# A graph network and an expert layer: the row gathers of GpSimd written out, their index columns read in place

## The chip, the cores and the metric

One core of a Trainium2 chip runs the whole program in one launch. The metric is the device time of that core in microseconds (us), from its first to its last instruction and a little around it. All times below are of that core.

## The reference

The computation is a graph layer and then an attention layer over a second graph with four small experts. Cut to what matters here:

```python
# stage 1: message passing, 6250 nodes, 106250 edges
h = relu(layernorm(x) @ Wp.T + bp)
agg = segment_sum(edge_weight[:, None] * (h ** 2)[src], dst)      # one row of 128 floats per edge
x = x + h @ W1.T + b1 + sqrt(agg) @ W2.T + b2
# stage 2: graph attention, 131072 edges and self loops, 4 heads of 4 features
a = layernorm(x) @ W_gat
e = leaky_relu(a_src[src] + a_dst[dst])
alpha = segment_softmax(e, dst)
scores = f(segment_sum(a[src] * alpha, dst))                     # per node, 4 numbers
# the two best of four experts are mixed
out = sum(gate[e] * (gelu(x @ W1[e] + b1[e]) @ W2[e] + b2[e]) for e in range(4))
x = x + out
```

Both stages read one row of a table for each edge: `hp_tab[src]` (128 floats) in stage 1, `src_tab[src]` (24 floats) in stage 2.

## The kernel before

**Stage 1.** The edges lie in GG = 104 groups of ET = 8 columns of 128 edges. For each column one indirect DMA of GpSimd (POOL) fetches 128 rows of `hp_tab` into `g_ring`, which has two slots of eight columns. VectorE (DVE) makes eight one-hot matrices for a group (`one_hots`, L1056), TensorE (PE) multiplies the eight fetched tiles by them (`aggregate`, L780), and VectorE adds the result to the aggregate (`add_window`, L1064). Between the groups VectorE works through the sort of the second graph's edges: a table `STEPS`, made by `plan_steps`, gives each of the first 84 groups a part of it, about 7 us by its own costs. GpSimd may write a slot again when the group two before has been multiplied (`mm_done`). In the listing and the profile an indirect DMA of GpSimd stands as an instruction of that engine (DMA_INDIRECT): the time in which it makes the descriptors. The tile names in the profile are those of the memory: `ring` holds `g_ring`, `g_cols` holds `srcT`, `big_h` holds the records of stage 2.

**The index columns.** The source numbers of all edges of stage 1 lie in `srcT`, those of stage 2 in `s_src`, one column per indirect DMA. The gathers run in loops, so a column's place depends on a register. Therefore `gather_pair` copies 16 columns (two groups) to `g_idx` (L457) and `gather_chunk` 32 columns to `f_idx` (L514), and the indirect DMAs (L462, L518) read their column from the copy at a fixed place. Behind each copy and each second wait stands `apart` (L302), a one-element product that gives the waiting something to hang on before the first DMA.

**Between the stages** GpSimd copies seven pieces of h (L494) and scatters 49 columns of logits (L500), whose indices it reads in place from `st_idx`.

**Stage 2.** The sorted edges lie in up to NCH = 32 chunks of CH = 32 columns; 25 of them hold edges in this run. GpSimd gathers a chunk into one of two slots of `rec_in`, when the chunk two before has been read (`in_free`). VectorE scans each chunk (`scan_chunk`, L1375 on), ScalarE (ACT) takes its exponentials (L640) between the activations of the experts, which TensorE computes at the same time. How many chunks there are is a value in memory, so each engine's loop has conditionals on it. After the last chunk GpSimd gathers 49 columns of records with indices in place from `e_idx` (L539), waiting first for all stores of records (`rec_st`), and VectorE ends with the gates and the mixing of the experts.

Of the kernel before, what the change touches and what calls it, by code (L numbers as in the profile page):

```python
# [16 lines left out]
I32 = mybir.dt.int32  # L17
# [5 lines left out]
P = 128  # L23
# [11 lines left out]
ET = 8  # L35
EGN = ET * P
GG = 104
# [5 lines left out]
CH = 32  # L43
NCH = FC // CH
# [26 lines left out]
def gnn_ffn(nc, x, gsrc, gdst, gw, WpT, bp, W1T, b1, W2T, b2, Wgat, att_src, att_dst, b_gat,  # L71
            ln_gamma, ln_beta, mW1, mb1, mW2, mb2, fsrc, fdst, out, debug):
    ctx = ExitStack()
    with ctx:
        def sb(name, shape, dt=F32):
            return ctx.enter_context(nc.sbuf_tensor(name, shape, dt))

        def sem(name):
            return ctx.enter_context(nc.semaphore(name))
# [6 lines left out]
        hp_tab = dram("hp_tab", (NP, P))  # L86
# [16 lines left out]
        def carve(whole, at, n):  # L103
# [117 lines left out]
        base_all = sb("base_all", [P, GG])  # L221
        far = sb("far", [1, 1], I32)
        far_cols = sb("far_cols", [P, 2, ET])
        g_idx = sb("g_idx", [P, 2, 2 * ET], I32)


        s_src = sb("s_src", [P, FC], I32)
# [2 lines left out]
        row_i = sb("row_i", [P, 2], I32)  # L230
        run = sb("run", [P, RW])
        pen = sb("pen", [P, FC])
        f_idx = sb("f_idx", [P, 2, CH], I32)
        first_idx = sb("first_idx", [P, 1], I32)
        cum = sb("cum", [P, 6, 64])
        has = sb("has", [P, NT])
# [28 lines left out]
        rel_rdy, ge_tp, ge_ev = sem("rel_rdy"), sem("ge_tp"), sem("ge_ev")  # L265
        far_idx, far_gath, far_oh, far_mm, far_add, agg_done = (sem("far_idx"), sem("far_gath"), sem("far_oh"),
                                                                sem("far_mm"), sem("far_add"), sem("agg_done"))
        idx_cp, oh_rdy, mm_done, add_done = sem("idx_cp"), sem("oh_rdy"), sem("mm_done"), sem("add_done")
        gath = [sem(f"gath{i}") for i in range(2)]
        key_rdy, key_tp = sem("key_rdy"), sem("key_tp")  # L270
        key_cp = sem("key_cp")
# [6 lines left out]
        sq_done, o_mm, x2_rdy, x2_out = sem("sq_done"), sem("o_mm"), sem("x2_rdy"), sem("x2_out")  # L278
        t2_done, t2_ev, g_mm, tab_rdy, tab_out = sem("t2_done"), sem("t2_ev"), sem("g_mm"), sem("tab_rdy"), sem("tab_out")
        zero_rdy, zero_out, a_scat, a_in, af_in = sem("zero_rdy"), sem("zero_out"), sem("a_scat"), sem("a_in"), sem("af_in")  # L280
        fidx_cp = sem("fidx_cp")
        feat_tp = sem("feat_tp")
        bias_in, ln_rs, h_cp, feat_ev = sem("bias_in"), sem("ln_rs"), sem("h_cp"), sem("feat_ev")
        fgath = [sem(f"fgath{i}") for i in range(2)]
# [144 lines left out]
        @block.gpsimd  # L429
        def _(pool):  # L430
            pool.memset(ident[:, :], 0.0).then_inc(pool_c, 1)
            pool.memset(lower[:, :], 1.0).then_inc(pool_c, 1)
            pool.iota(iota_i, [[1, P]], base=0, channel_multiplier=0).then_inc(pool_c, 1)
            pool.iota(part_i[:, :], [[0, 1]], base=0, channel_multiplier=1).then_inc(pool_c, 1)
            pool.wait_ge(pool_c, 4)
            pool.affine_select(out=ident[:, :], in_=ident[:, :], compare_op=ALU.not_equal, fill=1.0,
                               base=0, pattern=[[-1, P]], channel_multiplier=1).then_inc(pool_c, 1)

            pool.affine_select(out=lower[:, :], in_=lower[:, :], compare_op=ALU.is_gt, fill=0.0,
                               base=0, pattern=[[1, P]], channel_multiplier=-1).then_inc(pool_c, 1)  # L440

            pool.memset(aggT, 0.0).then_inc(clear, 1)
            pool.memset(tab[:, :, :], 1.0).then_inc(clear, 1)

            with pool.Fori(0, NG) as g:
                pool.wait_ge(h_ev, g + 1)
                pool.tensor_copy(hT[:, bass.ds(g * GN, GN)], h_now).then_inc(hT_cp, 1)

            def gather_pair(p, h, first):

                for s in range(2):
                    if not first:
                        pool.wait_ge(mm_done, 2 * p + s - 1)
                        if s == 1:
                            apart(pool, 4)
                    if s == 0:
                        pool.tensor_copy(g_idx[:, h, :], srcT[:, bass.ds(2 * p, 2), :].rearrange("p a j -> p (a j)")  # L457
                                         ).then_inc(idx_cp, 1)
                        pool.wait_ge(idx_cp, p + 1)
                        apart(pool)  # L460
                    for j in range(ET):
                        pool.indirect_dma_start(out=g_ring[:, s, j, :], out_offset=None, in_=hp_tab,  # L462
                                                in_offset=bass.IndirectOffsetOnAxis(
                                                    ap=g_idx[:, h, s * ET + j:s * ET + j + 1], axis=0)
                                                ).then_inc(gath[s], 16)

            pool.wait_ge(consts, 1)
            pool.wait_ge(cols_ev, 3)
            pool.wait_ge(ge_ev, 2)
            pool.wait_ge(hp_out, 16 * NG)  # L470
            gather_pair(0, 0, True)
            with pool.Fori(0, (GG // 2 - 2) // 2) as i:
                for k in (1, 2):
                    gather_pair(2 * i + k, k % 2, False)
            gather_pair(GG // 2 - 1, 1, False)


            with pool.If(pool.value_load(far[0:1, 0:1], min_val=0, max_val=1) > 0):
                pool.wait_ge(mm_done, GG)
                with pool.Fori(0, GG) as g:  # L480
                    pool.tensor_copy(g_idx[:, 0, 0:ET], srcT[:, bass.ds(g, 1), :].rearrange("p a j -> p (a j)")).then_inc(far_idx, 1)
                    pool.wait_ge(far_idx, g + 1)
                    apart(pool)
                    for j in range(ET):
                        pool.indirect_dma_start(out=g_ring[:, 0, j, :], out_offset=None, in_=hp_tab,
                                                in_offset=bass.IndirectOffsetOnAxis(ap=g_idx[:, 0, j:j + 1], axis=0)
                                                ).then_inc(far_gath, 16)
                    pool.wait_ge(far_mm, (g + 1) * NT)
                    apart(pool, 4)


            def copy_h(g):
                after(pool, o_mm, g)
                pool.tensor_copy(h_now2, hT[:, bass.ds(g * GN, GN)]).then_inc(h_cp, 1)  # L494

            def scatter_logits(g):

                pool.wait_ge(tab_rdy, g + 1)
                for t in range(g * GT, (g + 1) * GT):
                    pool.indirect_dma_start(out=adst_edge, out_offset=bass.IndirectOffsetOnAxis(ap=st_idx[:, t:t + 1], axis=0),  # L500
                                            in_=adst[:, t, :], in_offset=None).then_inc(a_scat, 16)

            pool.wait_ge(agg_done, 1)
            pool.wait_ge(sorted_s, 1)
            pool.wait_ge(zero_out, 48)
            for g in range(NG):
                copy_h(g)
                if g >= 3:
                    scatter_logits(g - 3)
            for g in range(NG - 3, NG):  # L510
                scatter_logits(g)

            def gather_chunk(c, s):
                pool.tensor_copy(f_idx[:, s, :], s_src[:, bass.ds(c * CH, CH)]).then_inc(fidx_cp, 1)  # L514
                pool.wait_ge(fidx_cp, c + 1)
                apart(pool)
                for j in range(CH):
                    pool.indirect_dma_start(out=rec_in[:, s, j, :], out_offset=None, in_=src_tab,  # L518
                                            in_offset=bass.IndirectOffsetOnAxis(ap=f_idx[:, s, j:j + 1], axis=0)
                                            ).then_inc(fgath[s], 16)  # L520

            pool.wait_ge(tab_out, 32 * NG)

            pool.indirect_dma_start(out=a_first[:, :], out_offset=None, in_=adst_tab,
                                    in_offset=bass.IndirectOffsetOnAxis(ap=first_idx[:, :], axis=0)).then_inc(af_in, 16)
            for c in range(2):
                gather_chunk(c, c)
            chunks = pool.value_load(row_i[0:1, 0:1], min_val=2, max_val=NCH)
            with pool.Fori(1, NCH // 2) as i:
                for s in range(2):  # L530
                    with pool.If(chunks > 2 * i + s):
                        pool.wait_ge(in_free, 2 * i + s - 1)
                        gather_chunk(2 * i + s, s)


            pool.wait_ge(rec_st[0], 16 * (NCH // 2 + 1))
            pool.wait_ge(rec_st[1], 16 * (NCH // 2 + 1))
            for t in range(NT):
                pool.indirect_dma_start(out=node_r[:, t, :], out_offset=None, in_=rec_tab,  # L539
                                        in_offset=bass.IndirectOffsetOnAxis(ap=e_idx[:, t:t + 1], axis=0)  # L540
                                        ).then_inc(r_in[0 if t < YT * YS else 1], 16)
                if t == NT // 4:
                    pool.wait_ge(c_rdy, 1)
                    pool.indirect_dma_start(out=carry_tab, out_offset=bass.IndirectOffsetOnAxis(ap=carry_idx[:, :], axis=0),
                                            in_=carried[:, 0:CR], in_offset=None).then_inc(c_scat, 16)
# [1079 lines left out]
```

## Time and profile before

| | |
|---|---|
| median of 3 runs | 2558.38 us (2554.13 to 2559.96) |
| the profiled execution: its own time | 2558.08 us |
| its span, first to last instruction | 2556.3 us |
| gathers of stage 1 on GpSimd (832) | 94.0 to 1226.9 us |
| gathers of stage 2 on GpSimd (800) | 1359.1 to 2377.2 us |
| from the last gather of stage 2 to the end | 179.1 us |

The span is measured inside the profiled execution; 1.8 us lie around it. Times in the rows below count from the span's start. "issue" in a row is idle time of an engine in which it waited for nothing that the profile shows. A name with a small q (POOLq) is that engine's sequencer.

### The profile page before, as it was taken

Reading aid. Unit: us, or ns where it says so; the run is one execution under the profiler, and the core shown is the slowest. Engines: PE = TensorE matmul, PEld = TensorE weight load, DVE = VectorE, ACT = ScalarE, POOL = GpSimd, SP = SyncE. Lnnn points to the kernel's source line nnn. Section 1 sums busy time; section 2 is a strip of 40 time slices with the busy share of each in tenths; the row PEclk is TensorE's granted clock in tenths of the full one; section 3 lists DMA queues with packets and bytes.
Section 4 is the critical chain, followed back from the end, with each engine's and each line's share of the span. In section 5 each row is a group of like instructions: output and inputs, shape, how many; then the busy total and the mean of one; then the engine's idle time right before and its main releaser. Section 6 shows DMA issues by size and latency. Waiting matters only on the chain.

```text
span 2556.3 us, 23237 instructions
## 1 busy us (share of the span) xinstructions
PE 1432.4 (56%) x6355; PEld 1022.2 (40%) x6355; DVE 1170.7 (46%) x3143; ACT 349.8 (14%) x531; POOL 1779.5 (70%) x1963
## 2 busy tenths in 40 slices
PE   4432443343445443333686999999957878776000
PEld 3332333333444443333553656565534545443000
DVE  7577576657888884322353221212122121211398
ACT  2100000000000000000241332323222222212000
POOL 1578777777777777777357777777777777777530
PEclk9756665655666665556798999999978989888555
DMA  7221111111212211111133222222222212222665
GB/s 212 61 89 46 47 48 47 48 46 56 54 53 54 60 52 43 49 51 50 43 81 107 51 45 51 51 45 51 45 51 45 51 22 45 51 45 51 198 232 207
DMA packets 144747, 174.50 MB, mean 68 GB/s; under 512 B 61166, under 2 KB 113656, under 8 KB 144563
## 3 DMA queue, kind: packets, MB, share of 16 engines
q0 software_dynamic: 55424, 65.19, 12.0%
q1 hardware_dynamic: 76327, 76.53, 9.5%
q10 hardware_dynamic: 12940, 32.09, 3.7%
q8 instruction: 28, 0.46, 0.1%
q14 instruction: 28, 0.23, 0.0%
HBM read 114.90 MB, written 59.31 MB: 68 GB/s over the span
## 4 chain that ended last, share of the span: by engine, by line
POOL 38%; issue 28%; PE 16%; DVE 13%; DMA 1%; DVEq 1%; SPq 1%; ACT 1%; POOLq 0%; ACTq 0%
POOL big_h L518 29%; PE ps L780 9%; POOL ring L462 7%; DVE big_x L1543 2%; DVE big_t L1129 2%; DVE ring L1056 1%; DVE big_t L1130 1%; PE ps L796 1%; PE ps L842 1%; PE ps L747 1%; PE ps L843 1%; PE ps L859 1%; PE ps L788 1%; DVEq L1061 1%; SPq L321 1%
## 5 line engine op out<-in xcount | busy, mean ns | idle before, releaser
L462 POOL DMA_INDIRECT ring<-hp_tab,g_idx x832 | 841.9, 1012 | 246.0 <-issue 229.0
L518 POOL DMA_INDIRECT big_h<-src_tab,f_idx x800 | 766.6, 958 | 239.7 <-issue 236.2
L780 PE MATMUL ps<-ring 128*128 128x128 f32 x1664 | 382.6, 423 | 707.1 <-issue 512.8
L780 PEld LDWEIGHTS ps<-ring 128*128 128x128 f32 x1664 | 358.3, 327 | 727.2 <-issue 678.1
L897 PE MATMUL ps<-big_t,big_x 128*128 (+1 forms) x896 | 383.2, 585 | 145.7 <-ACT big_x L646 126.1
L909 PE MATMUL ps<-big_x 128*112 128x256 f32 x1792 | 440.2, 389 | 10.6 <-ACT big_x L646 10.6
L1375 DVE TENSOR_TENSOR big_h<-big_h 128x128 f32<-128x128 f32 x25 | 7.3, 292 | 797.4 <-DMA big_h<-src_tab,f_idx 797.4
L909 PEld LDWEIGHTS ps<-big_x 128*112 128x112 f32 x1792 | 304.1, 177 | 104.9 <-issue 21.2
L897 PEld LDWEIGHTS ps<-big_t,big_x 128*128 128x128 f32 x896 | 179.4, 206 | 317.4 <-issue 222.2
L1056 DVE TENSOR_SCALAR ring<-iota_row,g_cols 128x128 f32<-128x128 f32 x832 | 226.5, 365 | 5.4 <-PE ps L747 3.4
L603 ACT ACTIVATE hp_sb<-big_h 128x896 f32 (+1 forms) x7 | 6.7, 954 | 1172.1 <-DVE scrap L1285 1145.7
L1064 DVE TENSOR_TENSOR big_h<-big_h,ps 128x128 f32 x104 | 30.0, 289 | 294.7 <-PE ps L780 267.1
L646 ACT ACTIVATE big_x<-ps,b1m 128x448 f32<-128x448 f32 x224 | 134.2, 635 | 140.9 <-PE ps L897 139.6
L1158 DVE TENSOR_TENSOR big_t<-ps,big_t 128x2048 bf16<-128x2048 f32 x64 | 145.8, 2278 | 0.0
L663 ACT ACTIVATE ring<-ps 112x512 f32<-112x512 f32 x112 | 61.0, 601 | 293.0 <-PE ps L911 293.0
L1392 DVE TENSOR_TENSOR_SCAN big_h<-big_h,run 128x32 f32<-128x32 f32 x500 | 100.6, 286 | 0.9
L1161 DVE TENSOR_TENSOR big_t<-ps,big_t 128x1024 bf16<-128x1024 f32 x64 | 77.5, 1211 | 0.0
L911 PE MATMUL ps<-big_x,ones_bf 3*112 3x256 bf16 x224 | 69.9, 312 | 0.0
L539 POOL DMA_INDIRECT big_h<-rec_tab,e_idx x49 | 47.4, 967 | 29.7 <-DVE big_h L1408 15.1
L1123 DVE TENSOR_TENSOR big_t<-big_t 128x256 f32<-128x256 f32 x180 | 65.1, 423 | 1.2
L500 POOL DMA_INDIRECT adst_edge<-adst,st_idx x49 | 49.7, 1014 | 21.9 <-issue 13.4
L1543 DVE SCALAR_TENSOR_TENSOR big_x<-big_t,big_h,big_x 128x256 f32 (+1 forms) x148 | 61.6, 480 | 3.6 <-DVE big_x L1543 0.9
(288 smaller groups left out, 1134.3 us busy)
## 6 DMA issues: line engine op xcount, KB each, us to landing
y_tab<-ring ACTq DMA_DIRECT2D x14, 1792.0 KB, 7.6
big_t<-y_tab SPq DMA_DIRECT2D x9, 2048.0 KB, 10.2
ring<-hp_tab,g_idx POOLq DMA_INDIRECT x832
big_h<-src_tab,f_idx POOLq DMA_INDIRECT x800, 2.4
rec_tab<-big_h SPq DMA_DIRECT2D x25, 384.0 KB
big_x<-x SPq DMA_DIRECT2D x7, 896.0 KB, 11.5
x_tab<-big_x SPq DMA_DIRECT2D x7, 896.0 KB
big_x<-x_tab SPq DMA_DIRECT2D x1, 6272.0 KB, 22.4
```

What stands on the lines that cost most here:

```text
L462: pool.indirect_dma_start(out=g_ring[:, s, j, :], out_offset=None, in_=hp_tab, in_offset=bass.IndirectOffsetOnAxis(ap=g_idx[:, h, s * ET + ...
L518: pool.indirect_dma_start(out=rec_in[:, s, j, :], out_offset=None, in_=src_tab, in_offset=bass.IndirectOffsetOnAxis(ap=f_idx[:, s, j:j + 1 ...
L646: nc.scalar.activation(hid[:, e % 2, f, :], ps[:, f, 0:MB], ACT.Gelu, bias=b1m[:, e * FB + f:e * FB + f + 1]).then_inc(gelu_done, 1)
L780: mm = nc.tensor.matmul(ps[:, s, 0:P], g_ring[:, s, j, :], oh_ring[:, s, j, :], start=(j == 0), stop=(j == ET - 1))
L897: mm = nc.tensor.matmul(ps[:, f, 0:MB], w1m[:, e, k, f * P:(f + 1) * P], xn2T[:, k, bass.ds(b * MB, MB)], start=(k == 0), stop=(k == KD - 1))
L909: nc.tensor.matmul(at, hid[:, e % 2, f, q * MQ:(q + 1) * MQ], w2m[:, e, f, :], start=(f == 0), stop=False)
L911: nc.tensor.matmul(at, ones_bf[:, :], b2_parts[:, e, :], start=False, stop=True).then_inc(dn_mm, 1)
L1056: op = V.tensor_scalar(oh_ring[:, s, j, :], iota_row[:, :], at[0], at[1], ALU.is_equal, ALU.mult)
L1158: V.tensor_tensor(oh_lo[:, c % 2], bc(iota_ps.unsqueeze(1), [P, HIST_CH, P]), bc(lo_bf[:, cols].unsqueeze(2), [P, HIST_CH, P]), ALU.is_equ ...
L1161: V.tensor_tensor(oh_hi[:, c % 2], bc(iota_ps[:, 0:64].unsqueeze(1), [P, HIST_CH, 64]), bc(hi_bf[:, cols].unsqueeze(2), [P, HIST_CH, 64]), ...
L1392: op = V.tensor_tensor_scan(rec_out[:, s, :, n], dq[:, 0, :, h], vals[:, :, h, k], run[:, n:n + 1], ALU.mult, ALU.add)
L1543: ops.append(V.scalar_tensor_tensor(out=acc, in0=y_in[s][:, k, e, :], scalar=gate, in1=acc, op0=ALU.mult, op1=ALU.add))
```

## The change

All 104 groups of stage 1 are written out, one after the other, and each indirect DMA reads its column of `srcT` in place; the copy to `g_idx` and every `apart` in this part are gone. The wait for `mm_done` has a constant and stands on the group's first indirect DMA. In stage 2 the 30 chunks after the first two are written out, each behind its own conditional on the number of chunks, and read `s_src` in place; the copy to `f_idx` and its `apart` are gone, and the wait for `in_free` has a constant too. `g_idx` stays for the rarely taken branch for far edges, smaller. The semaphores of the two copies go. No other engine's program changes.

```diff
-            def gather_pair(p, h, first):
-
-                for s in range(2):
-                    if not first:
-                        pool.wait_ge(mm_done, 2 * p + s - 1)
-                        if s == 1:
-                            apart(pool, 4)
-                    if s == 0:
-                        pool.tensor_copy(g_idx[:, h, :], srcT[:, bass.ds(2 * p, 2), :].rearrange("p a j -> p (a j)")
-                                         ).then_inc(idx_cp, 1)
-                        pool.wait_ge(idx_cp, p + 1)
-                        apart(pool)
-                    for j in range(ET):
-                        pool.indirect_dma_start(out=g_ring[:, s, j, :], out_offset=None, in_=hp_tab,
-                                                in_offset=bass.IndirectOffsetOnAxis(
-                                                    ap=g_idx[:, h, s * ET + j:s * ET + j + 1], axis=0)
-                                                ).then_inc(gath[s], 16)
+            def gather_group(g):
+
+                if g >= 2:
+                    pool.wait_ge(mm_done, g - 1)
+                for j in range(ET):
+                    pool.indirect_dma_start(out=g_ring[:, g % 2, j, :], out_offset=None, in_=hp_tab,
+                                            in_offset=bass.IndirectOffsetOnAxis(ap=srcT[:, g, j:j + 1], axis=0)
+                                            ).then_inc(gath[g % 2], 16)
...
-            gather_pair(0, 0, True)
-            with pool.Fori(0, (GG // 2 - 2) // 2) as i:
-                for k in (1, 2):
-                    gather_pair(2 * i + k, k % 2, False)
-            gather_pair(GG // 2 - 1, 1, False)
+            for g in range(GG):
+                gather_group(g)
...
             def gather_chunk(c, s):
-                pool.tensor_copy(f_idx[:, s, :], s_src[:, bass.ds(c * CH, CH)]).then_inc(fidx_cp, 1)
-                pool.wait_ge(fidx_cp, c + 1)
-                apart(pool)
                 for j in range(CH):
                     pool.indirect_dma_start(out=rec_in[:, s, j, :], out_offset=None, in_=src_tab,
-                                            in_offset=bass.IndirectOffsetOnAxis(ap=f_idx[:, s, j:j + 1], axis=0)
+                                            in_offset=bass.IndirectOffsetOnAxis(ap=s_src[:, c * CH + j:c * CH + j + 1], axis=0)
                                             ).then_inc(fgath[s], 16)
...
-            with pool.Fori(1, NCH // 2) as i:
-                for s in range(2):
-                    with pool.If(chunks > 2 * i + s):
-                        pool.wait_ge(in_free, 2 * i + s - 1)
-                        gather_chunk(2 * i + s, s)
+            for c in range(2, NCH):
+                with pool.If(chunks > c):
+                    pool.wait_ge(in_free, c - 1)
+                    gather_chunk(c, c % 2)
```

This is GpSimd's program before, where the loop over the pairs of groups begins; one pass of it holds two pairs (ISA and REGISTER_ALU rows work out a wait's value in a register):

```order
L472 ISA
L457 ISA
L457 COPY g_idx<-g_cols 128x16
L459 REGISTER_ALU
L302 TENSOR_TENSOR scrap<-ones 128x1
L462 DMA ring<-hp_tab,g_idx 128x128 x8
L302 TENSOR_TENSOR scrap<-ones 128x1
L462 DMA ring<-hp_tab,g_idx 128x128 x8
```

And this is the same place after the change, between the end of the loop that copies h (L443 in the changed file) and the conditional on far edges:

```order
L445 COPY big_h<-big_t 128x896
L443 REGISTER_ALU
L443 COMPARE_AND_BRANCH
L452 DMA ring<-hp_tab,g_cols 128x128 x832
L464 TENSOR_LOAD far
L464 ISA x2
L464 COMPARE_AND_BRANCH
```

All 832 indirect DMAs of stage 1 now stand in a row with nothing between them, and read `g_cols` instead of `g_idx`. The second place is the loop over the chunks of stage 2, before:

```order
L531 COMPARE_AND_BRANCH
L532 REGISTER_ALU
L514 ISA
L514 COPY f_idx<-s_src 128x32
L515 REGISTER_ALU
L302 TENSOR_TENSOR scrap<-ones 128x1
L518 DMA big_h<-src_tab,f_idx 128x24 x32
L531 UNCONDITIONAL_BRANCH
```

The same place after the change, with the first two of the thirty conditionals:

```order
L513 COMPARE_AND_BRANCH
L501 DMA big_h<-src_tab,s_src 128x24 x32
L513 UNCONDITIONAL_BRANCH
L513 COMPARE_AND_BRANCH
L501 DMA big_h<-src_tab,s_src 128x24 x32
```

Each chunk keeps its two branches, and everything between the first branch and the chunk's DMAs is gone.

## Rows read from the trace of the kernel before

**Rows 1.** The page: span, and the chain that ended last by engine
```profile
span 2556.3 us, 23237 instructions
...
POOL 38%; issue 28%; PE 16%; DVE 13%; DMA 1%; DVEq 1%; SPq 1%; ACT 1%; POOLq 0%; ACTq 0%
```

**Rows 2.** Groups on POOL: busy us, mean ns | idle us before, releasers
```profile
L462 POOL DMA_INDIRECT ring<-hp_tab,g_idx x832 | 841.9, 1012 | 246.0 <-issue 229.0 <-PE ps L780 8.5
L518 POOL DMA_INDIRECT big_h<-src_tab,f_idx x800 | 766.6, 958 | 239.7 <-issue 236.2
...
L302 POOL TENSOR_TENSOR scrap<-ones 128x1 f32<-128x1 f32 x128 | 32.2, 251 | 7.1
L457 POOL COPY g_idx<-g_cols 128x16 int32 x50 | 12.9, 259 | 0.2
```

**Rows 3.** Waits of POOL: us in total, times, longest us
```profile
POOL big_h L518 <- issue: 236.2, 775, 0.3
POOL ring L462 <- issue: 229.0, 744, 1.8
...
POOL big_h L539 <- DVE big_h L1408: 15.1, 1, 15.1
POOL big_h L539 <- issue: 14.6, 48, 0.3
...
POOL ring L462 <- PE ps L780: 8.5, 28, 0.3
```

**Rows 4.** Line L462: ns min/median/max, first and last start
```profile
L462 POOL DMA_INDIRECT ring<-hp_tab,g_idx x832: 938/945/2655, 94.0 to 1226.0; - x167
```

**Rows 5.** Timeline of POOL, 1174 to 1188: start, us, [idle before]
```profile
1175.74 0.21 POOL L302 TENSOR_TENSOR scrap<-ones 128x1 f32<-128x1 f32 x1
1176.10 0.98 POOL L462 DMA_INDIRECT ring<-hp_tab,g_idx  x1 [0.15 <-issue]
1177.39 0.95 POOL L462 DMA_INDIRECT ring<-hp_tab,g_idx  x1 [0.31 <-issue]
...
1185.83 0.21 POOL L457 COPY g_idx<-g_cols 128x16 int32 x1
1186.12 0.19 POOL L302 TENSOR_TENSOR scrap<-ones 128x1 f32<-128x1 f32 x1
1186.45 0.99 POOL L462 DMA_INDIRECT ring<-hp_tab,g_idx  x1
```

**Rows 6.** The same view at 254, while VectorE sorts
```profile
254.18 0.56 POOL L457 COPY g_idx<-g_cols 128x16 int32 x1
254.82 0.65 POOL L302 TENSOR_TENSOR scrap<-ones 128x1 f32<-128x1 f32 x1
```

**Rows 7.** The same view in stage 2, at the last chunk
```profile
2336.70 0.23 POOL L514 COPY f_idx<-s_src 128x32 int32 x1
2337.01 0.19 POOL L302 TENSOR_TENSOR scrap<-ones 128x1 f32<-128x1 f32 x1
2337.34 0.99 POOL L518 DMA_INDIRECT big_h<-src_tab,f_idx  x1
```

**Rows 8.** The same view: an indirect DMA with a wait of its own
```profile
1357.46 0.99 POOL L524 DMA_INDIRECT a_first<-adst_tab,first_idx  x1 [0.31 <-issue]
```

**Rows 9.** The chain in order of time, before the first gather after stage 2
```profile
2391.56 0.74 issue
```

**Rows 10.** Timeline of POOL: a stop inside a group of stage 1
```profile
1167.19 0.94 POOL L462 DMA_INDIRECT ring<-hp_tab,g_idx  x1 [1.76 <-issue]
```

**Rows 11.** Timeline of PE: one group's matmuls
```profile
1177.38 3.63 PE L780 MATMUL ps<-ring 128*128 128x128 f32 x16 [8.00 <-DMA ring<-hp_tab,g_idx]
```

**Rows 12.** Waits of the other engines in stage 2
```profile
DVE big_h L1375 <- DMA big_h<-src_tab,f_idx: 797.4, 25, 32.8
...
ACT big_h L640 <- DVE big_h L1384: 333.1, 24, 33.3
```

**Rows 13.** Line L514, sequencer: ns min/median/max, first and last start
```profile
L514 POOLq FUSED_REGOPS  x23: 46/46/57, 1429.6 to 2322.3; - x23
```

More of the change, by code:

```diff
@@ L223, in gnn_ffn @@
         far_cols = sb("far_cols", [P, 2, ET])
-        g_idx = sb("g_idx", [P, 2, 2 * ET], I32)
+        g_idx = sb("g_idx", [P, ET], I32)
         s_src = sb("s_src", [P, FC], I32)
@@ L232, in gnn_ffn @@
         pen = sb("pen", [P, FC])
-        f_idx = sb("f_idx", [P, 2, CH], I32)
         first_idx = sb("first_idx", [P, 1], I32)
@@ L267, in gnn_ffn @@
                                                                 sem("far_mm"), sem("far_add"), sem("agg_done"))
-        idx_cp, oh_rdy, mm_done, add_done = sem("idx_cp"), sem("oh_rdy"), sem("mm_done"), sem("add_done")
+        oh_rdy, mm_done, add_done = sem("oh_rdy"), sem("mm_done"), sem("add_done")
         gath = [sem(f"gath{i}") for i in range(2)]
@@ L280, in gnn_ffn @@
         zero_rdy, zero_out, a_scat, a_in, af_in = sem("zero_rdy"), sem("zero_out"), sem("a_scat"), sem("a_in"), sem("af_in")
-        fidx_cp = sem("fidx_cp")
         feat_tp = sem("feat_tp")
@@ L480, in _ @@
                 with pool.Fori(0, GG) as g:
-                    pool.tensor_copy(g_idx[:, 0, 0:ET], srcT[:, bass.ds(g, 1), :].rearrange("p a j -> p (a j)")).then_inc(far_idx, 1)
+                    pool.tensor_copy(g_idx[:, :], srcT[:, bass.ds(g, 1), :].rearrange("p a j -> p (a j)")).then_inc(far_idx, 1)
                     pool.wait_ge(far_idx, g + 1)
@@ L485, in _ @@
                         pool.indirect_dma_start(out=g_ring[:, 0, j, :], out_offset=None, in_=hp_tab,
-                                                in_offset=bass.IndirectOffsetOnAxis(ap=g_idx[:, 0, j:j + 1], axis=0)
+                                                in_offset=bass.IndirectOffsetOnAxis(ap=g_idx[:, j:j + 1], axis=0)
                                                 ).then_inc(far_gath, 16)
```

## The prediction

> **What bounds the kernel now.** I read the page first, then GpSimd's groups and waits, then its timeline at the seams between groups, and last the waits of the other engines.
>
> The chain that ended last [rows 1] is 38% POOL and 28% "issue". "Issue" is idle time with no cause shown, so the reader should ask whose it is. GpSimd's waits [rows 3] answer: 236.2 us of it stand before L518 and 229.0 us before L462, in pieces of 0.3 us. One such piece stands before nearly every indirect DMA: 236.2 / 775 = 0.305 us. It belongs to the DMA like its own 0.945 us [rows 4]; together the pace is one DMA in 1.25 us. The 832 and 800 gathers [rows 2] last from 94.0 to 1226.9 and from 1359.1 to 2377.2, 84% of the span, with no wait for another engine to speak of: L462 waited for PE 28 times, at most 0.3 us each [rows 3], which is that same piece under another name.
>
> The other engines follow. In stage 2 VectorE waited 797.4 us for gathered chunks, and ScalarE 333.1 us for VectorE [rows 12]. In stage 1 a group's matmuls begin when its last gather has landed, and take 3.63 us [rows 11]. They end at 1181.0; the gather that may overwrite that slot starts at 1186.45 [rows 5]. So `mm_done` is 5.4 us early. What is taken off GpSimd's path is taken off the end, one for one, as long as those 5.4 us and VectorE's idle time are not used up.
>
> **The change part by part.** *Seams inside a pair* (51). In the quiet part of stage 1 [rows 5] the one-element product starts as the DMA before it ends, and the next DMA starts 1176.10 - 1175.74 = 0.36 us later. With nothing between, it is 0.305. Saved: 51 x 0.055 = 2.8 us.
>
> *Seams between pairs* (51). Copy, product and start: 1186.45 - 1185.83 = 0.62 us instead of 0.305. Saved: 51 x 0.315 = 16.1 us.
>
> *The first DMA behind a product* takes 0.98 to 0.99 us [rows 5], the plain one 0.945 [rows 4]. If that goes too: 102 x 0.043 = 4.4 us. Low sum for stage 1, at quiet prices: 23.3 us, and 0.7 for the copy and product before the very first gather, 24.0.
>
> *The same under load.* While VectorE sorts, the copy took 0.56 instead of 0.21 and the product 0.65 instead of 0.19 [rows 6]. So there is more to save, unless the DMA that takes their place is held up as they were. The upper bound comes from the groups [rows 2]. Beside the DMAs' own 841.9 us, stage 1 spent 246.0 idle before them, 13.4 in 52 copies (the row has 50 of them with 12.9), and in products 39.3 less stage 2's 25 x 0.27 = 6.7, so 32.6: 292.0 us in all. After the change there remain 831 x 0.305 = 253.5, and the stops of the next paragraph, 8.7: 262.2. Saved: 29.8, with the shorter first DMAs 34.2 us. Nothing says which of 24.0 and 34.2, since the DMAs are stretched under load too (mean 1012 against 945 ns) [rows 2, 4]. I take the middle: **29 us**.
>
> *Stops.* Seven times in stage 1, once in exactly 112 gathers, GpSimd stood 1.6 to 1.8 us inside a group (the first one 0.6); one of them is the row [rows 10]. A loop's pass has 32 gathers, and 112 is no multiple of that, so I leave them where they are. Were they the loop's, all that they have over 0.30 us each, 8.7 us, would go too.
>
> *Stage 2.* A seam is 2337.34 - 2336.70 = 0.64 us [rows 7] instead of 0.305, and the DMA behind it 0.99 instead of 0.945: 25 x (0.335 + 0.045) = **9.5 us**. VectorE is nearly idle here, so load changes little.
>
> *Reading the index column in place.* The trace has an example: the 49 gathers L539 read `e_idx` in place in straight code, with 14.6 / 48 = 0.304 us before each [rows 3]. Their table and row size are those of stage 2. I take nothing.
>
> *Branches and register work.* They were hidden and stay so. The last register operation ahead of a chunk's wait ran at 2322.3 [rows 13], the copy that it belongs to at 2336.70 [rows 7]: the sequencer was 14.4 us ahead, eleven DMAs. Cost: nothing. If that cover were gone, 30 chunks with two short branches each would show. After the last chunk seven conditionals are skipped; behind them GpSimd waits 15.1 us for VectorE anyway [rows 3].
>
> *The wait on the DMA itself.* 102 waits for `mm_done` and 23 for `in_free` now stand directly on an indirect DMA. Where such a wait is long over, the trace shows one: `a_first` waits for `tab_out` and starts 0.31 us after the DMA before it [rows 8]. Cost: nothing; the other bound is the first rival.
>
> Sum: 29 + 9.5 = 38.5 us. Against the profiled execution's own time: 2558.1 - 38.5 = 2519.6, **2520 us**. That execution is 0.3 us from the median of the runs, so nothing is added.
>
> Who is late next? Nobody, I think. A group's period shrinks by 0.28 us, and `mm_done` stays 5 us early. In stage 2 a chunk comes 0.4 us sooner to a VectorE that waits 32 us for each [rows 12]. The tail's 179 us follow the last gather.
>
> One rule of the Trainium skill speaks of code like this ("Runtime: NRT & Kernel Launch", section "Instruction fetch mechanics"): prefetch of code is sequential, and a taken branch that leaves the window of two pages makes the engine wait for a page. By that rule the 832 written-out DMAs are harmless, and only the thirty jumps over and out of chunk bodies could cost. No row before shows such a wait on GpSimd in stage 2, where the longest "issue" is 0.3 us [rows 3]; the sum takes nothing for it.
>
> **The rivals.**
>
> *The wait holds the DMA up (slower).* The first gather after stage 2 began 0.74 us after its release [rows 9]. There the engine had been idle. If an indirect DMA with a wait of its own always needed that, 125 x (0.74 - 0.305) = 54.4 us would be added: 2558.1 - 38.5 + 54.4 = 2574 us. It decides from 38.5 / 125 = 0.31 us per wait on. For it: only one row speaks against it [rows 8]. 5%.
>
> *The written-out code starves GpSimd (slower).* The price of a stop is 1.76 - 0.30 = 1.46 us [rows 10]. One for each of 30 conditionals is 43.8 us, which gives 2563 us. It decides from 1.3 us per conditional on. Against it: a lead of 14.4 us would have to be used up first. The skill's rule in the same section would put such stops at jumps that leave the window. 4%.
>
> *The load follows.* What the copies suffered from VectorE, the DMAs now suffer, and the first DMA of a group stays at 0.99: 18.9 in stage 1, 8.4 in stage 2, 0.7 at the start give 2530 us. For it: the DMAs are stretched by 67 ns each already. 28%.
>
> *The stops go with the loop, and the full price with them:* 34.2 + 8.7 + 9.5 = 52.4 gives 2506 us. 8%.
>
> *Another engine paces.* VectorE in the sort or ScalarE between chunks takes up what GpSimd gives; then stage 2's part alone arrives, 2549 us, or nothing. Against it: the 5.4 us, and the waits in stage 2 [rows 12]. 5%, of which 3 end within 0.2%.
>
> **How the numbers follow.** The forecast, 2515 to 2526 us, has 50%. With the rivals' 28, 8, 5, 5 and 4 that is all. The range from 2508 to 2537 holds the forecast, the load rival and part of the stops rival, about 8 in 10. A measurement of this kernel tells 0.2% (5 us) from no change. Faster by more: 50 + 28 + 8 + 2 = 88%. Within: 3%. Slower: 5 + 4 = 9%.
>
> **What the changed profile would show.** Between any two gathers of a stage 0.30 us, at the seams too; a gap of 0.74 there is the first rival, gaps over 1 us at chunk heads the second. L452's busy time at 842 less 4 or so confirms the price of load; near 850 it is the load rival. The span of stage 1's gathers should be 1132.9 - 29 = 1104 us, that of stage 2's 1018.1 - 9.5 = 1008.6. Stops of 1.7 us every 112 gathers should still stand. The prediction is wrong if the gathers' own mean moves: 10 ns on each of 1632 are 16 us.

## The result and the profile after

The changed kernel takes 2523.52 us (median of 4 runs, 2520.42 to 2524.73) where the kernel before takes 2559.17 us (4 runs). The ratio is 0.986, with a 95% interval from 0.984 to 0.988: 35.7 us faster, against 38.5 us forecast and a time of 2520 us in a range from 2508 to 2537.

The page of the changed kernel, to be laid beside [rows 1] and [rows 2]. L452 is now the gather of stage 1, L501 that of stage 2:

```profile
span 2520.6 us, 22712 instructions
...
POOL 65%; issue 22%; DVE 5%; PE 5%; DMA 1%; SPq 1%; ACT 1%; DVEq 0%; POOLq 0%; ACTq 0%
...
L452 POOL DMA_INDIRECT ring<-hp_tab,g_cols x832 | 842.7, 1013 | 270.6 <-issue 265.6
L501 POOL DMA_INDIRECT big_h<-src_tab,s_src x800 | 766.9, 959 | 243.8 <-issue 243.8
```

The chain now runs over GpSimd for 65% of the span. That says only that the links between seams are unbroken, since copies and products no longer interrupt the row of DMAs; the bound is the same. The columns to read are the busy times: 841.9 before and 842.7 after in stage 1, 766.6 and 766.9 in stage 2. In sum nothing was saved inside the gathers (what hides behind that sum comes below). All of the net saving lies between them.

The waits, beside [rows 3], with times and the longest:

```profile
POOL ring L452 <- issue: 265.6, 831, 2.1
POOL big_h L501 <- issue: 243.8, 800, 0.3
...
POOL big_h L521 <- DVE big_h L1390: 15.1, 1, 15.1
```

Every one of the 831 and 800 intervals now belongs to "issue", and in stage 2 the longest is 0.3 us, at the conditionals too. No wait for PE or for VectorE has taken the place of the copies. The seams themselves, in GpSimd's timeline at the first gather of group 103, which carries a wait of its own, and at that of chunk 24, behind a conditional and a wait (answering to [rows 5] and [rows 7]):

```profile
1192.38 0.94 POOL L452 DMA_INDIRECT ring<-hp_tab,g_cols  x1 [0.30 <-issue]
...
2301.73 0.94 POOL L501 DMA_INDIRECT big_h<-src_tab,s_src  x1 [0.30 <-issue]
```

Both are gathers like any other: 0.30 us idle, then 0.94 us. TensorE's timeline shows what is left of the cover that [rows 11] showed:

```profile
1183.82 3.78 PE L762 MATMUL ps<-ring 128*128 128x128 f32 x16 [6.33 <-DMA ring<-hp_tab,g_cols]
```

The matmuls of group 101 end at 1187.6, and the gather that may overwrite their slot starts at 1192.38: 4.8 us early, after 5.4 before.

From the first and last gathers of each stage, one row of each kernel run in this study. The first two columns are the median of the runs and the profiled execution's span; the others are parts of that span, in us:

| kernel | median | span | stage 1 | between | stage 2 | stops in stage 1 |
|---|---|---|---|---|---|---|
| before | 2559.17 | 2556.3 | 1132.9 | 132.2 | 1018.1 | 0.6, six of 1.6 to 1.8 |
| the change | 2523.52 | 2520.6 | 1108.3 | 129.1 | 1010.5 | seven of 2.0 to 2.2 |
| stage 1 alone | 2532.15 | 2529.7 | 1109.7 | 129.4 | 1017.2 | seven of 2.0 to 2.3 |
| stage 2 alone | 2551.89 | 2544.7 | 1130.4 | 131.9 | 1009.3 | 0.7, six of 1.7 to 1.9 |
| written out, copies kept | 2559.56 | 2554.4 | 1132.9 | 132.1 | 1016.6 | 0.6, six of 1.7 to 1.9 |
| a product on each wait | 2538.35 | 2534.1 | 1114.1 | 134.0 | 1013.1 | 1.3, six of 2.0 to 2.1 |
| work at the stops | 2526.05 | 2525.0 | 1110.1 | 132.0 | 1009.0 | six of 1.4 to 1.5 |
| work off the stops | 2530.27 | 2531.5 | 1113.9 | 134.4 | 1010.1 | seven of 2.0 to 2.1 |
| work before the stops | 2528.50 | 2530.1 | 1115.1 | 132.6 | 1009.2 | seven of 2.0 to 2.1 |
| half rows | 2525.62 | 2523.9 | 1108.0 | 132.3 | 1011.0 | seven of 1.9 to 2.1 |
| before, no sort | 2508.56 | 2506.2 | 1086.4 | 130.8 | 1016.5 | seven of 1.6 to 1.8 |
| the change, no sort | 2479.24 | 2479.7 | 1063.0 | 134.1 | 1009.3 | seven of 2.0 to 2.2 |

A stop is an interval of over 0.5 us between two gathers. The same code of stage 1 stands in two pairs of rows (before and stage 2 alone, the change and stage 1 alone) and differs by 2.5 and 1.4 us, which is how well one profile tells a stage.

The variants were timed in three sets, each beside the kernel before, whose median was 2559.76 us beside the first four, 2556.14 beside the three with added work and the one with half rows, and 2560.34 beside the two without the sort. The ratios below are to these, so medians of different sets are not to be subtracted from each other to the microsecond.

So the span's 35.7 us are: stage 1 24.6 and its start 0.2, stage 2 7.6, between the stages 3.1, the tail 0.1.

### The profile page after: what moved, and what is told of

Its sections match the earlier page's. It is cut to its first block, busy times and chain, and to the rows that moved or that the text cites. A ratio compares the mean times of both kernels' runs of the same rounds, so it can differ in the third digit from the quotient of the medians.

```text
span 2520.6 us, 22712 instructions
## 1 busy us (share of the span) xinstructions
PE 1437.1 (57%) x6355; PEld 1026.0 (41%) x6355; DVE 1168.5 (46%) x3143; ACT 349.6 (14%) x531; POOL 1729.4 (69%) x1758
## 4 chain that ended last, share of the span: by engine, by line
POOL 65%; issue 22%; DVE 5%; PE 5%; DMA 1%; SPq 1%; ACT 1%; DVEq 0%; POOLq 0%; ACTq 0%
POOL ring L452 33%; POOL big_h L501 30%; DVE big_x L1525 2%; PE ps L824 1%; PE ps L729 1%; PE ps L825 1%; PE ps L841 1%; SPq L319 1%; POOL big_h L521 0%; PE ps L835 0%; PE ps L719 0%; DMA big_h<-carry_tab 0%; POOL adst_edge L486 0%; ACT big_t L603 0%; DVE big_t L1009 0%
## 5 line engine op out<-in xcount | busy, mean ns | idle before, releaser
L452 POOL DMA_INDIRECT ring<-hp_tab,g_cols x832 | 842.7, 1013 | 270.6 <-issue 265.6
L501 POOL DMA_INDIRECT big_h<-src_tab,s_src x800 | 766.9, 959 | 243.8 <-issue 243.8
L628 ACT ACTIVATE big_x<-ps,b1m 128x448 f32<-128x448 f32 x224 | 134.1, 634 | 139.5 <-PE ps L879 138.6
```

What stands on the lines that cost most here:

```text
L452: pool.indirect_dma_start(out=g_ring[:, g % 2, j, :], out_offset=None, in_=hp_tab, in_offset=bass.IndirectOffsetOnAxis(ap=srcT[:, g, j:j + ...
L628: nc.scalar.activation(hid[:, e % 2, f, :], ps[:, f, 0:MB], ACT.Gelu, bias=b1m[:, e * FB + f:e * FB + f + 1]).then_inc(gelu_done, 1)
```

## The experiments

**Each stage by itself.** The first kernel has the changed code of stage 1 and the old loop and copies of stage 2, the second the reverse.

```diff
-            gather_pair(0, 0, True)
-            with pool.Fori(0, (GG // 2 - 2) // 2) as i:
...
+            for g in range(GG):
+                gather_group(g)
```

> Stage 1's gathers written out and read in place, stage 2 as before. If what went was the copies and products at the seams, one for one: 25 us faster than before (ratio 0.990), gathers of stage 1 in 1108 us as in the whole change, those of stage 2 in 1018 us as before, and the seven stops in stage 1 at 2.1 us. If the two stages help each other, or the time between them shrank for stage 2's sake: 22 us or less. If the written-out form brought something beyond the seams: more than 27 us.

Measured: 27.6 us faster, ratio 0.9893 (0.9868 to 0.9918). Stage 1 took 1109.7 us, stage 2 1017.2, the stops 2.0 to 2.3 us.

> Stage 2's chunks written out and read in place, stage 1 as before. Seams alone: 8 us faster (ratio 0.997), gathers of stage 2 in 1010.5 us, of stage 1 in 1133 us with stops of 1.7 us. The 3 us that went between the stages (132.2 to 129.1 us) then show in this run or in the one with stage 1 alone, or in neither if they are scatter. If conditionals in written-out code cost something, the gaps at chunk heads exceed 0.31 us.

Measured: 7.9 us faster, ratio 0.9971 (0.996 to 0.9982). The two add up to 35.5 us, the whole change's gain within 0.2. The 3 us between the stages went with stage 1's code, not with stage 2's.

**Written out, copies kept.** Both stages are written out, with every copy and product where it was. The registers' work and the loops' branches go, and nothing else.

```diff
             gather_pair(0, 0, True)
-            with pool.Fori(0, (GG // 2 - 2) // 2) as i:
-                for k in (1, 2):
-                    gather_pair(2 * i + k, k % 2, False)
-            gather_pair(GG // 2 - 1, 1, False)
+            for p in range(1, GG // 2):
+                gather_pair(p, p % 2, False)
```

> Both stages written out, but with each copy of index columns and each one-element product kept. If the seams' instructions are the whole gain: as before within 3 us (2556 to 2562), stops at 1.7 us. If the register work and the loops' branches had a part in the gain: 5 us or more faster than before. If written-out code lengthens the stops: stops at 2.1 us and 3 us slower than before.

Measured: 2559.56 us, ratio 1.0 (0.9991 to 1.001), the stops at 1.7 to 1.9 us. Writing the loops out is worth nothing by itself and costs nothing. It is what allows the copies to go. This also settles the rival of the starving engine. Only GpSimd's program changed, and one queue of instructions carried more, as the pages' rows of it show, first before, then after the change (packets, MB, share):

```profile
q14 instruction: 28, 0.23, 0.0%
```

```profile
q14 instruction: 41, 0.34, 0.0%
```

Thirteen packets of 8 KB more, and no interval of GpSimd in stage 2 over 0.3 us: no wait for code shows. For the 1664 DMAs that the written-out program has more, they are 64 bytes each. By the Trainium skill ("Runtime: NRT & Kernel Launch", section "Instruction fetch mechanics") sequential code is prefetched, and a taken jump out of a window of two pages of 256 instructions waits for its page. The trace agrees for the first half. No run here tries the second: a jump over a chunk skips 32 DMAs, about 2 KB by the 64 bytes (an estimate), which is well inside that window.

**A product on each wait.** The whole change, with each wait moved from the gather to a one-element product ahead of it.

```diff
                 if g >= 2:
                     pool.wait_ge(mm_done, g - 1)
+                    product(pool)
...
                     pool.wait_ge(in_free, c - 1)
+                    product(pool)
```

> The whole change, but each wait (102 for the slots of stage 1, 23 for those of stage 2) stands on a one-element product ahead of the group's first DMA. If a wait on an indirect DMA that is long over costs nothing: 102 x (0.06 + 0.04) + 23 x (0.06 + 0.04) = 12 us slower than the whole change, about 2535. If the DMA is held up by a wait of its own: no slower than the whole change, or faster.

Measured: 2538.35 us, ratio to before 0.9924 (0.9899 to 0.995), 14.8 us slower than the whole change. The stages give 5.7 + 2.6 = 8.3 of it, the stretch between them, which has no such product, 5.0. So the 12 us expected of the products were 8.3, and the shortfall lies in stage 1: 10.2 expected, 5.7 measured, while the gathers' busy time there fell from 842.7 to 835.4 us. The products took over a part of the gathers' load. A seam in its timeline:

```profile
1167.37 0.21 POOL L300 TENSOR_TENSOR spare<-ones 128x1 f32<-128x1 f32 x1
1167.73 0.98 POOL L459 DMA_INDIRECT ring<-hp_tab,g_cols  x1 [0.15 <-issue]
1169.01 0.94 POOL L459 DMA_INDIRECT ring<-hp_tab,g_cols  x1 [0.30 <-issue]
```

0.36 us from the gather before to the gather after, which then takes 0.98: the prices of [rows 5]. An indirect DMA with an elapsed wait of its own is cheaper than one behind a product, so the 0.74 us of [rows 9] belong to an engine that really waited. The first rival is out.

**Work at, away from and ahead of the stops.** The stops grew from 1.7 to 2.1 us, which I had not expected. They fall behind the first gather of groups 14, 28 ... 98. If a stop ends at a time that GpSimd does not set by its own work just before, then the stop shrinks by as much as that work takes. Three kernels put five products ahead of the first gather of seven groups: of those groups, of the groups half way between (7, 21 ...), and of the groups before them (13, 27 ...). The condition has `g % 14 == 7` and `g % 14 == 13` in the other two.

```diff
                 for j in range(ET):
+                    if j == 0 and g >= 7 and g % 14 == 0:
+                        for _ in range(5):
+                            product(pool)
```

> The whole change, with five one-element products ahead of the first gather of groups 14, 28, ... 98, the groups in whose second gather the seven stops fall. The five take about 1.2 us more than a bare seam. If a stop ends at a time that GpSimd's own work does not set, as the longer stops after the change suggest: stops of 0.9 instead of 2.1 us, and no change of the time, 2523 us. If a stop is a job of fixed length: stops stay at 2.1 us, 8 us slower, 2531 us.

> The same five products, ahead of groups 7, 21, ... 91, half way between the stops. Both theories of the stop: stops of 2.1 us; products 7 x 1.2 us = 8 us slower than the whole change, 2531 us. It measures what the work costs away from a stop.

> The same five products, ahead of groups 13, 27, ... 97, one group (10 us) before each stop. If the end of a stop is set by something that began more than 10 us earlier: free as at the stops, 2523 us, stops of 0.9 us. If it is set by the last gathers before it (what they move must land first): stops of 2.1 us and 2531 us.

The work was smaller than expected, since a product starts 0.14 us after the one before it and takes 0.19: 0.93 us from gather to gather instead of 0.305, and 0.04 on the gather behind, 0.66 us in all. This is one of these stops in the changed kernel (the first gather of group 28, and the second behind the stop):

```profile
406.80 0.95 POOL L452 DMA_INDIRECT ring<-hp_tab,g_cols  x1 [0.31 <-issue]
409.80 1.08 POOL L452 DMA_INDIRECT ring<-hp_tab,g_cols  x1 [2.06 <-issue]
```

The same with the work at the stop:

```profile
406.44 0.94 POOL L461 DMA_INDIRECT ring<-hp_tab,g_cols  x1 [0.30 <-issue]
407.40 0.76 POOL L300 TENSOR_TENSOR spare<-ones 128x1 f32<-128x1 f32 x5
408.31 0.98 POOL L461 DMA_INDIRECT ring<-hp_tab,g_cols  x1 [0.15 <-issue]
410.69 1.70 POOL L461 DMA_INDIRECT ring<-hp_tab,g_cols  x1 [1.40 <-issue]
```

And with the work one group earlier, at another stop:

```profile
1136.59 0.76 POOL L300 TENSOR_TENSOR spare<-ones 128x1 f32<-128x1 f32 x5
1137.50 0.98 POOL L461 DMA_INDIRECT ring<-hp_tab,g_cols  x1
...
1147.52 0.94 POOL L461 DMA_INDIRECT ring<-hp_tab,g_cols  x1 [0.30 <-issue]
1150.53 0.94 POOL L461 DMA_INDIRECT ring<-hp_tab,g_cols  x1 [2.07 <-issue]
```

The stop shrinks by 0.66 us, all that the work took, when the work stands right ahead of it, and by nothing when it stands eight gathers earlier. Stage 1 took 1110.1 us with work at the stops, and 1113.9 and 1115.1 with the same work elsewhere. In the seventh case, group 14 under VectorE's load, the five products took 2.48 us and no stop was left. So a stop ends at a time that is counted from something between the start of the group before and the start of its own. The traces say from what: in all twelve kernels, at all 83 stops, the gather behind the stop starts 3.19 to 3.49 us after the end of the 112th gather (or its multiple), the last one of the group before. From the start of the gather right before the stop it is 1.9 to 3.2 us, from the end of the 110th 5.7 to 6.9: both vary more. What GpSimd does in those 3.3 us, say a copy, a product and one gather, costs nothing there. It is not a wait for bytes: in the changed kernel's last stop, from 1141.45 to 1143.54 us, the last packet of GpSimd's queue ended at 1142.63. The whole kernels' times (2526.05, 2530.27, 2528.50; intervals of the ratios 0.9864 to 0.9897, 0.9875 to 0.9908, 0.9874 to 0.9907) don't tell the three apart. Nor did work at the stops leave the time at the 2523 us expected: stage 1 took 1.8 us more than in the changed kernel, about what one profile tells, and the stretch between the stages 2.9 more. The verdict rests on the stops.

**Half rows.** Each gather of stage 1 fetches 64 instead of 128 floats. The table is taken as twice as many rows of half the length, and the indices stay, so these are half rows from the first half of the table and not those of the edges' sources. The other half of the slots is zero. The aggregate is wrong by both; the number of rows per gather stays.

```diff
+            pool.memset(g_ring[:, :, :, P // 2:P], 0.0).then_inc(half_clr, 1)
...
-                    pool.indirect_dma_start(out=g_ring[:, g % 2, j, :], out_offset=None, in_=hp_tab,
+                    pool.indirect_dma_start(out=g_ring[:, g % 2, j, 0:P // 2], out_offset=None,
+                                            in_=hp_tab.rearrange("n (a f) -> (n a) f", a=2),
```

> The whole change, but each gather of stage 1 fetches 64 instead of 128 floats per row, with the other half of the slots set to zero once, so the aggregate is not the reference's. If the stops count gathers (or descriptors): seven stops at the same gathers, 114, 226 and so on. If they count bytes: at every second of these, three of them. If they are waits for landing: shorter ones. GpSimd's pace of 1.25 us per gather stays.

Measured in one run: 2525.62 us, the stops at gathers 114, 226 ... 786 as ever, 1.9 to 2.1 us long. They count gathers, not bytes, and they hardly depend on how much the gathers move.

**Without the sort.** Both kernels without 152 of the 153 compare stages of the sort and the transposes between them, VectorE's heaviest work beside the gathers of stage 1 (its busy time falls from 1170.7 to 943.4 us); the edges of stage 2 stay unsorted.

```diff
-    for k, j in STAGES:
+    for k, j in STAGES[-1:]:
```

> The kernel before with 152 of the sort's 153 compare stages (and their transposes) left out, so the edges of stage 2 are not sorted and its output is not the reference's; all else runs. It takes VectorE's heaviest work away from beside the gathers of stage 1. If that work stretches GpSimd: the gathers of stage 1 have a mean near 0.96 instead of 1.01 us, and stage 1 takes 1090 us or less instead of 1133. If not: 1133 us.

> The whole change with the same stages left out; compared with the kernel before without them. If what VectorE does to GpSimd is handed on from the seams to the gathers (load is conserved): stage 1 gains nearly the same as with the sort, 22 to 25 us. If the seams' longer times under load were really saved in the whole change: the gain without the sort is only 19 us or less.

Measured: 2508.56 us (ratio to before 0.9806, 0.9787 to 0.9825) and 2479.24 us (0.9682, 0.9661 to 0.9702). Stage 1 took 1086.4 and 1063.0 us: the change gains 23.4 us there without the sort, and 24.6 with it. The whole kernel gains only 29.3: the stretch between the stages is 3.3 us longer in the changed kernel's profile here, where it was 3.1 shorter with the sort. The gathers' rows, first of the kernel before without the sort:

```profile
L462 POOL DMA_INDIRECT ring<-hp_tab,g_idx x832 | 802.0, 964 | 247.1 <-issue 233.2 <-PE ps L780 6.7
```

Then of the changed kernel without it:

```profile
L452 POOL DMA_INDIRECT ring<-hp_tab,g_cols x832 | 797.4, 958 | 270.6 <-issue 265.6 <-DMA hp_tab<-hp_sb 4.9
```

Here the gathers did get 4.6 us shorter, against the 4.4 us forecast for the first gather of each group. With the sort their sum did not. Before the change the sort costs stage 1 1132.9 - 1086.4 = 46.5 us: 841.9 - 802.0 = 39.9 in the gathers, and 6.6 in all that lies between them. After it, 1108.3 - 1063.0 = 45.3 us, all in the gathers (842.7 - 797.4). The load is handed on nearly whole.

Which of VectorE's instructions do it can be read from the trace of the kernel before, by what lies beside a gather. Beside nothing but histogram instructions (TENSOR_TENSOR, one operand in PSUM, L1158 and L1161) 93 gathers took 0.945 us, as in the quiet part; beside nothing but compare instructions with both operands in SBUF (L1123) 34 took 1.285 us. The same groups after the change: 126 at 0.945 and 34 at 1.358 us. ("Beside": over 0.3 us of the gather's time, and under 0.15 us of any other instruction of VectorE.)

## Why the prediction was right, and where it was not

*The bound.* Right. GpSimd's row of gathers was the path, and the 32.2 us that left its two stages left the end, one for one. Nobody was late next.

*Seams, written-out form, waits, index columns in place.* Right, each shown: with the copies kept the gain is 0; with a product on each wait the seams of before come back; a wait or a conditional costs a gather nothing, and neither does a column of `srcT` or `s_src`, since the gathers' medians stand at 945 and 946 ns.

*Stage 1, mis-sized.* Forecast 29 us, as the middle of 24.0 and 34.2; measured 24.6 and 0.2 at the start. Taken apart by the forecast's own terms, the upper sum of 34.2 came out so:

| term | forecast | measured |
|---|---|---|
| time between gathers, without the stops' share | 29.8 | 29.1 |
| first gathers of 103 groups, shorter | 4.4 | 3.9 |
| the other gathers, longer | nothing | -4.6 |
| the stops, longer | nothing | -3.8 |

Two terms put at nothing came to 8.4 us. The stops: I left them where they were, and their sum rose from 10.8 to 14.6 us (7 x 2.08). That they end at a time of their own is shown; so the seven seams ahead of them were worth nothing. The other gathers: the load that copies and products had carried came back in them; without the sort they took 2.0 us less after the change, not 4.6 more. The load rival had this mechanism, but took it for 2530 us, with the first gather of a group staying at 0.99; of its 10 us against the forecast about half came, and its first gathers did not: in the quiet part they went from 0.981 to 0.945 us. What "nothing says which" hid was decidable in kind, not in size, from the rows: gathers were stretched by 67 ns already [rows 2, 4], so whatever steps into a copy's place can be stretched as well.

That the lower sum, 24.0, lies nearest to the 24.8 is luck. It leaves out the stops too. Without what they took back, stage 1 gained 28.4 us with the sort and 26.1 without it, where the quiet prices give 23.3: seams cost more than in [rows 5] even without the sort.

*Stage 2.* Forecast 9.5, measured 7.6 in the trace and 7.9 as a kernel of its own. The seams gave 24 x 0.335 = 8.0. The first gathers of 24 chunks did get 1.2 us shorter, from 0.994 to 0.945 us each, but the other 776 took 1.5 us more (0.957 to 0.959 us in the mean). In the four kernels with copies in stage 2 that mean is 0.955 to 0.957, in the eight without them 0.957 to 0.960: a part seems to be handed on here too. The first chunk's seam lies between the stages.

*Between the stages.* Not forecast: 3.1 us. About 0.3 of it is the first chunk's copy. The rest lies where the path runs over TensorE's work on the outputs, and goes with its granted clock: 0.3 us in the last group's 16 matmuls (3.78 and 3.45 us), 1.1 in the first tile and 1.4 in the last. These are the stretches that hold the first tile's matmuls, from 8 us after the last gather on, before and then after the change (columns as in a view by windows: busy time of each engine, granted clock, DMA share, GB/s):

```profile
1235.00:1245.00 10.00, 8.52 (x27) 7.05 (x28) 0.06 (x1) 0.95 (x1) 0.93 (x1) 0.64 0.00 1
```

```profile
1210.00:1220.00 10.00, 7.97 (x28) 6.41 (x28) 0.72 (x2) 1.61 (x2) 1.56 (x2) 0.83 0.00 0
```

Before, the clock of the first ten microseconds was 0.64 on average, after it 0.83: it rose from the lower of its two levels (1.2 and 2.4 GHz) about 6 us after the first matmul in the one and 3.5 us after it in the other. A pair of those matmuls shows as 1.06 us at the lower level and 0.59 at the higher. In the last tile it is 14 matmuls, before and then after:

```profile
1334.95 3.07 PE L853 MATMUL ps<-ident,ring 128*128 128x128 f32 x14 [1.55 <-DVE adst L1322]
```

```profile
1308.70 1.72 PE L835 MATMUL ps<-ident,ring 128*128 128x128 f32 x14 [1.55 <-DVE adst L1304]
```

Over all twelve kernels this stretch took 129.1 to 134.4 us. Both kernels with exactly the changed stage 1 had the short one, and the six others whose stage 1 is written out without the copies had 132.0 to 134.4. Whether the changed kernel gets it in every run is left open; the 2 or 3 us are in its 35.7. The forecast of 38.5 had nothing for them: the two stages alone gave 32.2, so that the whole came as close as 35.7 is partly luck.

*The chances.* The two slower rivals (2574 and 2563 us) are excluded by the seams of 0.30 us. "The stops go with the loop" is too: they went up.

## What to carry to other kernels

Where GpSimd's indirect DMAs are the path, count what stands between two of them: here a copy of indices with its product cost 0.3 us a seam, and writing the loop out was worth exactly the copies that it made needless. Of a seam's price under load, count only a part as gained: an engine that stretches the removed instruction stretches its successor too, here by 4.6 us where 33 went. The quiet price alone, 23.3 us, was too low by 5.1. And before a gain is counted at a place, look for a stall right behind it; if the stall's end is not set by the work that is removed, it takes the gain back, here 3.8 us.

## What the runs showed of the hardware

- An indirect DMA of GpSimd with 128 rows takes 0.945 us, and 0.305 us pass before the next, whether its rows have 256 or 512 bytes (half rows: 843.0 us for 832 gathers, the change: 842.7), and whether a wait that is over or a conditional stands ahead of it.
- In stage 1 one DMA in exactly 112 (the 114th, the 226th ... the 786th) did not start before 3.19 to 3.49 us had passed since the end of the DMA two before it (83 stops in twelve kernels). With one plain gather between, GpSimd stood still for 2.1 us, and for less by what a seam took there. In stage 2, with rows of 96 bytes, there was none in 800. The cause is open. The size of rows (256 or 512 bytes, the half rows in one run) and the form of the code (loop or written out) are not it.
- The sort on VectorE cost GpSimd about 46 us in stage 1 though the two share no data. In the kernel before, gathers beside its instructions with both operands in SBUF took 1.285 us in the mean, those beside instructions with one operand in PSUM 0.945. By the Trainium skill ("DMA: Bandwidth & Descriptors", section "SWDGE vs HWDGE vs iDMA") GpSimd writes the descriptors of such DMAs to memory from which some modes of VectorE lock it out; the runs without the sort show the size of the effect and agree in direction, but no trace here shows in which mode the slowing instructions ran, so that cause is not shown.
- Five one-element products in a row on GpSimd took 0.76 us, one took 0.20: the next one starts 0.14 us after the one before.
